# A transformer block on eight cores: output products moved between stages, and the up matrix made ternary by rounding

## What was changed

It does five things. (1) The order of the bank pairs of the maxima is shifted by one job, so that the last three jobs use other banks. (2) Six output products, not four, stand beside the maxima, in the order of heads 0, 1, 4, 6, 7, 2, in place of dummy products ("warm"); the other two (3, 5) stand directly behind the first and the second score job of the exponential loop; ACT evacuates all eight, DVE none; their weights 4, 6 and 7 are loaded earlier. (3) Two of the gate matrix's four magnitude passes stand beside the maxima, two in the loop. (4) The gate's four sign passes on ACT stand behind the last exponential, and so the up matrix's loads are issued later; the latent query weights are also loaded after all output products. (5) The up matrix is made ternary as the other two are: one magnitude pass on ACT (instead of a sign pass and a magnitude pass), a scaling with rounding on DVE (instead of a comparison with multiplication), and a sign pass on ACT.

```
-MAX_JOBS = [(4 * (n // 8) + 2 * (n % 2), n % 8 // 2, 2 + 2 * (n % 3)) for n in range(32)]
+MAX_JOBS = [(4 * (n // 8) + 2 * (n % 2), n % 8 // 2, 2 + 2 * ((n + 1) % 3)) for n in range(32)]
 BESIDE = [...
-          ("values", 3, 0), ("values", 3, 1), ("warm", 0), ("warm", 0),
-          ("warm", 0), ("none",), ("outputs", 0), ("warm", 1), ("outputs", 1), ("warm", 0), ("warm", 0),
-          ("outputs", 2), ("warm", 1), ("outputs", 3), ("warm", 0), ("warm", 0)]
+          ("values", 3, 0), ("values", 3, 1), ("outputs", 0), ("none",),
+          ("outputs", 1), ("none",), ("none",), ("outputs", 2), ("none",), ("outputs", 3), ("none",),
+          ("outputs", 4), ("none",), ("outputs", 5), ("warm", 0), ("none",)]
-OUTPUTS_AT = [2, 6, 10, 14]
-SUMS_AT = [3, 7, 11]
-SIGNS_AT = [23, 26, 29]
+OUTPUT_HEADS = [0, 1, 4, 6, 7, 2, 3, 5]
+SUMS_AT = [6, 10]
...
 # SP
+            sp.wait_ge(sems["rope_m"], 12)
+            load_wox(4)
+            sp.wait_ge(sems["rope_l"], 6)
+            load_wox(6)
+            load_wox(7)
             sp.wait_ge(sems["vT_ps"], 2)
...
             load("in_wqr0", (wqr0[:, :], wqr[0:P, :]))
-            load_ffn(1, (0, 1, 2))
             sp.wait_ge(sems["pv"], 4 * KC)
             sp.wait_ge(sems["den"], KC)
             load("in_wqr1", (wqr1[:, :], wqr[P:2 * P, :]))
-            load_ffn(1, (3,))
-            sp.wait_ge(sems["st_ps"], 2 * H)
             load("in_rope_x", (ropex_sb[:, :, :], rope_cross))
+            load_ffn(1)
             load_ffn(2)
...
 # PE
-            warm_up(12, 7)
+            warm_up(16, 7)
...
             scores(0)
+            values_to_outputs(6, 1)
             scores(1)
+            values_to_outputs(7, 0)
             for j in range(0, 2 * H, 2):
...
-                if j == 10:
+                if j == 12:
                     sum_weights(0)
...
-                if j in OUTPUTS_AT:
-                    values_to_outputs(4 + OUTPUTS_AT.index(j), 1)
...
 # ACT
             for j in range(2 * H):
                 exponentials(j)
                 if j == MAXIMA_AT + 3:
                     maxima(1)
+                if j in (1, 3):
+                    outputs_out(6 + j // 2, (j + 1) // 2 % 2)
                 if j in SUMS_AT:
-                    magnitudes(0, 1 + SUMS_AT.index(j))
-                elif j in SIGNS_AT:
-                    rounded_signs(0, SIGNS_AT.index(j))
+                    magnitudes(0, 2 + SUMS_AT.index(j))
+            rounded_signs(0, 0)
             act.wait_ge(sems["st_ps"], 2 * H)
             act.wait_ge(sems["in_wqr0"], 16)
             act.copy(wqr_hi[0][:, :], wqr0[:, :]).then_inc(sems["wqr_hi"], 1)
+            rounded_signs(0, 1)
+            rounded_signs(0, 2)
+            act.wait_ge(sems["in_wqr1"], 16)
+            act.copy(wqr_hi[1][:, :], wqr1[:, :]).then_inc(sems["wqr_hi"], 1)
             rounded_signs(0, 3)
             act.wait_ge(sems["pv"], 4 * KC)
             act.wait_ge(sems["den"], KC)
-            signs_and_sums(1, 0)
-            act.wait_ge(sems["in_wqr1"], 16)
-            act.copy(wqr_hi[1][:, :], wqr1[:, :]).then_inc(sems["wqr_hi"], 1)
-            signs_and_sums(1, 1)
-            signs_and_sums(1, 2)
+            magnitudes(1, 0)
+            magnitudes(1, 1)
+            magnitudes(1, 2)
...
-                    signs_and_sums(1, 3)
+                    magnitudes(1, 3)
...
             for p in range(HP):
                 act.copy(vp_hi[:, p, :], vp[:, p, :]).then_inc(sems["vp_hi"], 1)
+                if p == 3:
+                    rounded_signs(1, 0)
+                    rounded_signs(1, 1)
             act.wait_ge(sems["den"], KC)
+            rounded_signs(1, 2)
+            cross_exp(0)
+            rounded_signs(1, 3)
             magnitudes(2, 0)
-            cross_exp(0)
+            cross_exp(1)
             magnitudes(2, 1)
-            cross_exp(1)
             magnitudes(2, 2)
             cross_evacuate(0)
...
 # DVE
                 sum_probabilities(n)
-                if n < 4:
-                    copy_outputs(4 + n)
...
             thresholds(1)
             for quarter in range(2):
-                ternary(1, quarter)
+                scaled(1, quarter)
             mask_and_centre(0)
             rotate_queries(1)
+            scaled(1, 2)
+            scaled(1, 3)
             denominators(0)
-            ternary(1, 2)
             mask_and_centre(1)
             denominators(1)
-            ternary(1, 3)
             cross_low(0)
```

More of the change, by code:

```diff
@@ L88 @@
 kv_ps kv kr_ps kr kd kT_ps kT vT_ps vT ak_ps ak ak_twice vo_ps vo
-signs magic wabs gate_threshold wtot_ps wtot scaled gated ternary downed
+magic wabs gate_threshold wtot_ps wtot scaled gated ternary downed
 smax_ps smax nms nmt_ps nmt st_ps probs low_sum high_sum pv den at wo_ps x1
@@ L347, in _ @@
             load_ffn(0, (0,))
-            sp.wait_ge(sems["rope_m"], 12)
-            load_wox(4)
             sp.wait_ge(sems["v_ps"], NT)
@@ L354, in _ @@
             sp.wait_ge(sems["stack2b"], STACKED)
[L355 to L358, removed]
+            load_ffn(0, (2, 3))
             load("in_wo", (wo_sb[:, :, :], wo.rearrange("(c p) n -> p c n", p=P)))
-            sp.wait_ge(sems["vo_ps"], 5)
             sp.wait_ge(sems["ak"], 4)
             sp.dma_start(ak1[QC - P:P, :], ak1[0:QC - P, :]).then_inc(sems["ak_twice"], 16)
+            sp.wait_ge(sems["vo_ps"], HP)
             load("in_wdq", (wdq_sb[:, :, :].rearrange("p c n -> p (c n)"), wdq))
-            sp.wait_ge(sems["vo_ps"], HP)
             load("in_wqr0", (wqr0[:, :], wqr[0:P, :]))
-            load_ffn(1, (0, 1, 2))
             sp.wait_ge(sems["pv"], 4 * KC)
@@ L476, in keys_of_latent_queries, with values_to_outputs @@
                     reader[m] = ("ak", 2 * half + m + 1)
-            def values_to_outputs(p, b):
-                if p == 0:
+            def values_to_outputs(n, b):
+                p = OUTPUT_HEADS[n]
+                if n == 0:
                     pe.wait_ge(sems["vT"], 2)
@@ L487, in values_to_outputs @@
                 mm.then_inc(sems["vo_ps"], 1)
-                reader[b] = ("vo", p + 1)
+                reader[b] = ("vo", n + 1)
             def sum_weights(n):
@@ L895, in copy_out, with outputs_out @@
                 act.copy(to, ps[0:to.shape[0], b, 0:cols]).then_inc(sems[name], 1)
+            def outputs_out(n, b):
+                copy_out("vo", n + 1, vp[:, OUTPUT_HEADS[n], :], b)
             def evacuate_xt(n, b, to):
@@ L904, in high_parts @@
                     act.copy(parts_of[j][:, odd, :], rot[:, 2 * odd, :]).then_inc(sems["rope_h"], 1)
[L906 to L918, removed]
             def magnitudes(n, quarter):
@@ L928, in rounded_signs @@
             def rounded_signs(n, quarter):
-                act.wait_ge(sems["scaled"], 2 * n + quarter + 1)
+                act.wait_ge(sems["scaled"], 4 * n + quarter + 1)
                 if quarter == 0:
@@ L936, in rounded_signs @@
                 act.activation(w, wst[:, cols], ACT.Sign, bias=unmagic[:, :], saturate=False
[L937 to L941, removed]
+                               ).then_inc(sems[("gated", "ternary", "downed")[n]], 1)
             def values(t):
@@ L1068, in _ @@
                 elif work == "outputs":
-                    p = which[0]
-                    if p == 0:
+                    n_out = which[0]
+                    if n_out == 0:
                         act.wait_ge(sems["kd"], 4)
@@ L1074, in _ @@
                         act.wait_ge(sems["stack1b"], STACKED)
-                    copy_out("vo", p + 1, vp[:, p, :], p % 2)
+                    outputs_out(n_out, n_out % 2)
                 if n == 21:
                     maxima(0)
-                elif n == 30:
-                    magnitudes(0, 0)
+                elif n in (24, 28):
+                    magnitudes(0, n // 4 - 6)
             for j in range(2 * H):
@@ L1220, in thresholds @@
                     return
[L1221 to L1224, removed]
+                step(dve.reciprocal(wthr[:, n:n + 1], wsc[:, n:n + 1]))
                 settle()
[L1227 to L1232, removed]
             def scaled(n, quarter):
@@ L1297, in sum_probabilities @@
                                       ).then_inc(sems["high_sum" if kind else "low_sum"], 1)
-            def copy_outputs(p):
-                dve.wait_ge(sems["vo_ps"], p + 1)
-                dve.tensor_copy(vp[:, p, :], ps[:, 1, :]).then_inc(sems["vo"], 1)
             def normalise_heads(c):
```

## The computation

```
x = x + self_attention(layernorm(x))      # 16 query heads, 8 key heads
x = x + cross_attention(layernorm(x), ctx, seg)   # latent keys and values, 16 heads, 64 context rows
x = x + ffn(layernorm(x))

weight_quant(w): scale = max(mean(|w|), 1e-5);  q = clip(round(w / scale), -1, 1) * scale
ffn(h): hb(u) = act_quant(fwht(u)) @ weight_quant(w).T
        down(silu(gate(h)) * up(h))       # gate, up: 512 -> 2048, down: 2048 -> 512
cross: scores = q_nope.k_nope + q_rope.k_rope, masked by seg;  out = softmax(scores) @ (kv_c @ W_uv) @ W_o
```

## The kernel as it stood

| | us |
|---|---|
| median of 3 runs | 322.78 |
| lowest and highest | 310.17, 336.04 |
| the profiled execution | 312.42 |
| its span, slowest core (fastest core) | 310.6 (303.5) |
| PE busy | 281.8 (91%) |
| DVE busy | 239.6 (77%) |
| ACT busy | 164.8 (53%) |
| POOL busy | 109.0 (35%) |

### Its profile

One profiled execution on the slowest core, in us unless ns is written; L12 is line 12 of the kernel. 1 busy time (PEld: TensorE's weight loads), 2 busy tenths in 40 slices (PEclk: granted clock), 3 DMA queues, 4 the chain that ended last, 5 costly groups with the idle time before them and its releaser, 6 DMA issues.

```text
span 310.6 us, 5150 instructions; the slowest of 8 cores (303.5 to 310.6 us)
## 1 busy us (share of the span) xinstructions
PE 281.8 (91%) x2032; PEld 210.1 (68%) x2032; DVE 239.6 (77%) x360; ACT 164.8 (53%) x207; POOL 109.0 (35%) x101
## 2 busy tenths in 40 slices
PE   7899759999899899799999998898999999797986
PEld 6788648785432323234699998787789999695554
DVE  2699517989947698745666998998976779999993
ACT  2641301212488776998787232443757634657661
POOL 2338400001001054322645954424100666685500
PEclk9999969999979999999999999999999999999999
DMA  6999999969995010597000703300000000000002
GB/s 175 243 327 160 193 206 158 224 176 280 338 339 168 0 69 2 164 349 299 2 1 2 267 5 135 135 2 0 0 3 2 3 0 2 2 2 0 35 2 101
DMA packets 14168, 35.50 MB, mean 114 GB/s; under 512 B 1760, under 2 KB 2656, under 8 KB 12864
## 3 DMA queue, kind: packets, MB, share of 16 engines
q1 hardware_dynamic: 13488, 34.05, 40.0%
q0 software_dynamic: 656, 1.11, 1.2%
HBM read 29.07 MB, written 1.05 MB: 97 GB/s over the span
## 4 chain that ended last, share of the span: by engine, by line
PE 36%; DVE 15%; issue 4%; ACT 4%; POOL 3%; DVEq 0%; ACTq 0%
PE ps L700 7%; PE ps L571 4%; PE ps L602 3%; PE ps L712 3%; PE ps L587 2%; DVE f2s L1462 2%; PE ps L597 1%; PE ps L596 1%; PE ps L595 1%; POOL ex L1729 1%; PE ps L562 1%; PE ps L545 1%; PE ps L740 1%; PE ps L532 1%; PE ps L638 1%
## 5 line engine op out<-in xcount | busy, mean ns | idle before, releaser
L1263 DVE TENSOR_REDUCE negmax<-ps 128x2 f32<-128x1024 f32 x32 | 38.0, 1219 | 10.9 <-PE ps L514 9.6
L960 ACT ACTIVATE pt<-ps 128x1024 f32<-128x1024 f32 x32 | 30.9, 1023 | 8.4 <-PE ps L532 8.2
L514 PE MATMUL ps<-ks,qs 96*128 96x512 f32 x64 | 24.5, 468 | 5.6 <-issue 5.6
L532 PE MATMUL ps<-qs,ks 98*128 98x512 f32 x64 | 21.7, 445 | 3.9 <-ACT pt L960 2.2
L532 PEld LDWEIGHTS ps<-qs,ks 98*128 98x128 f32 x64 | 10.5, 194 | 21.2 <-ACT pt L960 15.0
L1692 POOL DMA_DIRECT2D qs<-rows x4 | 2.3, 588 | 58.6 <-ACT rows L951 58.6
L1007 ACT ACTIVATE sgate<-sg 128x512 f32<-128x512 f32 x16 | 10.1, 628 | 19.4 <-DVE sg L1412 19.3
L700 PE MATMUL ps<-fqT,up_w 128*128 128x128 bf16 x256 | 16.9, 219 | 3.0 <-DVE hid L1423 3.0
L712 PE MATMUL ps<-had_sb,hid 128*128 128x128 f32 x128 | 17.8, 282 | 1.1 <-ACT hx L1014 1.1
L1704 POOL TENSOR_SCALAR wst<-wst,wthr 128x2048 f32<-128x2048 f32 x4 | 9.8, 2466 | 23.9 <-DVE wthr L1219 14.2
L545 PE MATMUL ps<-pt,vw 128*32 128x512 f32 x128 | 17.9, 632 | 0.0
(11 more groups left out here) (202 smaller groups left out, 785.6 us busy)
## 6 DMA issues: line engine op xcount, KB each, us to landing
wox_sb<-in_wox SPq DMA_DIRECT2D x8, 512.0 KB, 13.0
wst<-in_gateT SPq DMA_DIRECT2D x4, 1024.0 KB, 14.0
wst<-in_upT SPq DMA_DIRECT2D x4, 1024.0 KB, 7.0
wst<-in_downT SPq DMA_DIRECT2D x4, 1024.0 KB, 5.3
qs<-parts SPq DMA_DIRECT2D x24, 128.0 KB, 12.8
wuqT_sb<-in_wuqT SPq DMA_DIRECT2D x2, 768.0 KB, 18.5
ks<-parts SPq DMA_DIRECT2D x12, 128.0 KB, 12.6
xcur<-in_x SPq DMA_DIRECT2D x4, 256.0 KB, 4.8
```

The costliest lines, as they stand in the source:

```text
L514: mm = pe.matmul(ps[:, b0 + u, :], qs[0:96, h + u, t * P:(t + 1) * P], ks[0:96, h // 2, :], start=True, stop=True)
L532: mm = pe.matmul(ps[:, b0 + u, :], ks[0:98, pair, kt * P:(kt + 1) * P], qs[0:98, 2 * pair + u, :], start=True, stop=True)
L960: act.activation(pt[j % 8][:, :], ps[:, b0:b0 + 2, :].rearrange("p b q -> p (b q)"), ACT.Exp, scale=SELF_SCALE).then_inc(sems["probs"], 1)
L1263: dve.tensor_reduce(negmax[:, t, h:h + 2], ps[:, b0:b0 + 2, :], AX.X, ALU.max, negate=True).then_inc(sems["smax"], 1)
```

## Forecast, written ahead of the run

Matrix, scalar and vector engines pace it in turn to 137.7 us, matrix work to 178.8 us, then the vector engine and what feeds it. 310 - 6.5 of gains + 3.5 of losses = 307 us, range 301 to 315.

## On the chip

Run time went up by 4.2%.

The changed kernel took 323.5 us (median of 5 runs, 321.16 to 342.1) where the kernel before, in the same series, took 312.9 us (310.17 to 336.04). The ratio is 1.0417, 95% interval 1.0358 to 1.0476: slower, by about 13 us. The profiled execution took 323.5 us; its slowest core had a span of 321.7 us, the fastest 313.8 us.

A forecast was written before the change was run, and what follows sets the result against it.

The forecast's parts named there:

- Beside the maxima: Start of the exponential stage: the other bank order lets the first scores start one maximum earlier, gaining about 1 us.
- Behind the exponentials: Gate signs there delay the up matrix's loads, which may cost up to 1 us at the next evacuation.
- a stall of 5 us: Slower case: late up loads make the scalar engine hold up transposed activations 5 us or more, loop gains 3: 316 us.
- The exponential loop: Up to 137.7 us: moved products gain 2 to 4 us; copies and sign passes taken off gain 1 to 2 us.
- After the loop, matrix work end to end: From 137.72 to 178.8 us the chain is all matrix work, so the first stage's gain is handed on whole.
- The cross attention: Behind the rotation at 178.9 us: scalings and a sign pass delay the denominators; stage ends 3 to 4 us later, net.
- The sum: Whole kernel: gains of about 6.5 us and losses of 3.5 us taken from 310 us give 307 us.

## Afterwards

### Why the prediction was wrong

I had predicted 307 us, 1% faster; the kernel became 4.2% slower. The main cause is that the scalar engine was made to ask for weight quarters that had not landed yet, in two places, with copies out of PSUM that the matrix engine needs standing behind them in its list. In the slowest core the matrix engine stood 3.7 us at the first place and 6.3 us at the second. With both places put back to the order of the kernel before, the cores that kept their clock (4 to 7) took 306.9 us, where the kernel before took 304.8 us and the whole change 314.7 us.

- **Beside the maxima.** I had counted 1 us of gain, because the new bank order lets the first exponential scores start one maximum earlier. They started 2.9 us later (mean of eight cores, 81.7 against 78.9 us). The gain itself was there, at 0.6 us: with the gate's magnitude passes put back it was 39.8 us from the first maximum job to these scores in three of cores 4 to 7, against 40.4 us before. Two magnitude passes of the gate matrix now stand between the evacuations of the output products; in the slowest core the scalar engine stood 5.9 us and 1.6 us for quarters of the gate matrix and the matrix engine 3.7 us behind it. Before, the first of the gate's magnitude passes started at 83.1 us, behind all copies, and its quarter was there. The failed step is that this place was priced without asking when the quarter lands that the moved pass needs. With these passes alone put back, cores 4 to 7 took 311.1 us, against 304.8 us for the kernel before; with the gate's sign passes and the up matrix's loads put back as well, 306.9 us.
- **Behind the exponentials.** I had given the later loads of the up matrix up to 1 us, which the sum then left out, and named a stall of 5 us only as the way in which I could be wrong. A stall is what happened: the matrix engine waited 2.5 to 6.3 us for transposed activations that the scalar engine copies behind the magnitude passes (in the slowest core the third pass started at 157.4 us and the copies right behind it, at 159.3 us). The stretch grew from 15.5 to 20.2 us. Then the wait was paid again: the 32 matmuls behind it took 5.6 us instead of 3.8 us, since the granted clock fell (0.71 around them in the slowest core). With the gate's signs and the up loads alone put back, the stretch was 15.3 us and cores 4 to 7 took 311.2 us. With the loads as late as ever but the copies of the activations placed ahead of two of the three passes, the wait vanished too and these cores took 309.9 us: what costs is the place in the list, not the loads' traffic.
- **The exponential loop.** I had counted about 5.5 us of gain, from products, copies and sign passes taken out of it. It took 53.5 us instead of 53.9 us; in the five cores in which none of the early stall fell into it, 52.2 us. The error was to add up the work taken from the matrix engine as if it alone set the pace. With the products and their copies moved as in the change, but the magnitude passes, the sign passes and the up matrix's loads put back, the loop gained nothing: at a granted clock of 0.94 it took 54.2 and 54.3 us where it had taken 53.4 us, and the matrix engine waited 7.3 to 7.7 us instead of 5.3 to 5.7 us, for exponentials and for the sums of the probabilities on the vector engine. With the sign passes out of the loop as well, and no late quarter asked for in front, it took 51.4 to 52.7 us, in part at a higher clock (52.7 us at 0.94). So the products gave nothing, and what gain there was came with the sign passes; how much of it is the clock is not separated.
- **After the loop, matrix work end to end.** True of the kernel before, and so a delay in it is handed on whole: the mean spans grew by 11.2 us, and the three losses less the loop's gain and an earlier start of the maxima of 0.6 us make 3.4 + 6.5 + 2.3 - 0.4 - 0.6 = 11.2 us.
- **The cross attention.** The mechanism was right: the cheaper passes of the up matrix lie off the path, and the first cross exponential queued behind a sign pass lengthens it. The size was 2.3 us where I had said 3 to 4 us: the first normalisation on GpSimd started 4.4 us later, as counted, but took 1.90 us instead of 3.85 us, which I had not foreseen. Putting the exponential ahead of that one sign pass, with the moved magnitude passes, sign passes and loads put back, brought the kernel to 1.0006 times the kernel before (0.9964 to 1.0049).
- **The sum.** I had put the gains together at about 6.5 us, though their parts (1 us, 2 to 4 us, 1 to 2 us) make 5.5 us in the middle, and had taken 3.5 us of losses, which leaves the late loads at nothing. Even the case in which I said I could be wrong came to 316 us, since it had neither the stall beside the maxima nor the lower clock behind a wait.

Cores 4 to 7 bear out the sizes: 311.2 - 306.9 = 4.3 us for the early waits, 311.1 - 306.9 = 4.2 us for the late ones, 306.9 - 304.8 = 2.1 us for the sign pass. Together with the 304.8 us of the kernel before they make 315.4 us, where the whole change took 314.7 us (error 1.4) on these cores of another chip. Not separated is how much of the late loads' delay comes from the late sign passes that free the buffer, and how much from the two other loads that were placed in front of them.

### What to carry to other kernels

When a pass that reads freshly loaded data is moved earlier, or its load later, look up when the data lands, on the slowest core, and what stands behind the pass in its engine's list: the wait is paid by everything there. Work taken off one engine of a loop in which three engines hand on to each other is worth only what the other two have to spare; read that from the waits, not from the busy time. A copy that the busiest engine waits for belongs ahead of bulk passes that nobody waits for yet.

### What the hardware showed that I had not expected

**Loads at different pace on different cores.** In the changed kernel three quarters of 1 MB were taken 3.9 us apart by the slowest core of one execution, and 2.5 us apart by the fastest of another (span 304.5 us, where its neighbours took up to 319.2 us). The cores of a single execution differ, and a program that waits for its loads turns this into time. What sets the pace of a core's loads is not shown here.

**A wait can be paid twice on the matrix engine.** Busy times and granted clock of three stretches of the changed kernel, slowest core: around the stall beside the maxima, behind the 6.3 us before the latent queries, and behind the wait of 2.65 us in the loop. Columns: stretch, us, busy us and instructions of each engine, PE clock, DMA share, GB/s.

```profile
78.00:88.00 10.00, 6.29 (x17) 3.05 (x18) 5.67 (x5) 5.82 (x8) 0.00 (x0) 0.68 1.00 345
...
160.00:166.00 6.00, 5.95 (x39) 5.98 (x40) 0.48 (x2) 1.17 (x4) 0.00 (x0) 0.71 0.01 3
```

```profile
117.50:122.50 5.00, 4.94 (x21) 1.70 (x22) 3.65 (x6) 1.94 (x2) 3.92 (x2) 0.66 0.00 0
```

The clock was 1.00 in the loop before its wait and 0.66 to 0.71 as the mean of these stretches, which lies between the lower of the two levels, 1.2 GHz, and the full 2.4 GHz. The Trainium skill, "TensorE: Matmul & The Clock Gate", Part 1, says that the array falls to half its clock when it has been idle and gets it back by being busy; these stretches agree. Not every wait was paid again: in the repeat of the changed kernel one core waited 2.45 us for its activations and its 32 matmuls took 3.81 us, close to the 3.74 us without a wait.

**GpSimd held up by a pass of the vector engine.** The same normalisation of 128x1024 took twice as long before as after. Timelines, GpSimd and DVE of the kernel before:

```profile
185.81 3.85 POOL L1729 TENSOR_TENSOR ex<-ex,xrec 128x1024 f32<-128x1024 f32 x1 [3.46 <-DVE xrec L1374]
```

```profile
185.64 2.26 DVE L1231 SCALAR_TENSOR_TENSOR up_w<-wst,wthr,up_w 128x2048 fp8e4<-128x2048 f32 x1
```

and of the changed kernel:

```profile
198.96 1.90 POOL L1702 TENSOR_TENSOR ex<-ex,xrec 128x1024 f32<-128x1024 f32 x1 [9.69 <-DVE xrec L1349]
```

```profile
198.79 1.16 DVE L1337 TENSOR_TENSOR ex<-ps,maskt 128x1024 f32<-128x1024 f32 x1
```

Before, DVE ran a pass that reads two tensors from on-chip memory; after, one that reads one of its two from PSUM. The Trainium skill, "GPSIMD Engine Reference", section 1, Specifications, states that GpSimd shares its interface to that memory with the vector engine, and that it contends with vector instructions that have two inputs there; the two rows agree, 3.85 us against 1.90 us. The doubling need not be half speed: the vector pass ended at 187.90 us and GpSimd's operation at 189.66 us, 1.8 us behind it, about what the whole operation takes alone, as if it had stood still until the pass was over. No run here varies the length of the pass to tell the two apart. It softened the loss in the cross attention: the first normalisation started 4.4 us later behind the rotation than before (11.3 against 6.9 us), and ended 2.4 us later.
